# Dealing the projections, transposes and bursts of a cross-attention step to other slots and PSUM banks

## The chip, the core and the metric

The kernel runs on one NeuronCore of a Trainium2 chip. The metric is the device time of one execution in microseconds (us). TensorE (PE) multiplies and transposes into PSUM, which has eight banks; VectorE (DVE) and ScalarE (ACT) read PSUM; GpSimd (POOL) works on SBUF; SyncE (SP) issues all DMAs, in program order, on one queue that 16 DMA engines serve. Each engine runs its own instruction stream in order and waits for the others by semaphores.

## The reference

A gated cross-attention layer and a gated mixture-of-experts feed-forward layer, for 32 batches of 100 query tokens, 361 context tokens, 256 channels and 16 heads of 16:

```
x = x + tanh(g_xattn) * attention(layernorm(x), ctx)      # softmax(Q K^T / 4) V, then Wo, with biases
x = x + tanh(g_ffn)   * moe(layernorm(x))                 # 8 experts, top 2 in one of 2 groups, sigmoid router,
                                                          # relu^2, plus a shared expert of 512
```

The scores, and what the router picks, need more than one pass of reduced precision: the kernel splits fp32 numbers into parts (hi and lo, or three bf16 parts) and adds up the products.

## The kernel before, in words

Phase 1 does attention as a software pipeline over batches. A step (`step(bl, bv, bm, be, bf)`) works on five batches at once: `bl` (three ahead) gets its K and Q projections, `bv` its V projection, `bm` its row maxima, `be` its scores, exps and product with V, and `bf` (one behind) its division, output projection and residual. `phase1` runs three steps at the start, a loop of three steps each, and the last ones written out. Phase 2 is the feed-forward layer; the change doesn't touch it.

Each engine's step is a loop over 16 slots, `for i in range(H)`. The constants at the head of the file say which piece stands in which slot, so they set the order on PE, ACT and DVE; a few pieces stand behind the loop. In a slot, PE does one row score for the next head (`row_scores`, L907: 100x361 into one of two row banks), of which DVE takes the negative maximum (`negmax`, L710). In twelve of the slots PE also does one unit of scores (`scores`, L974: four heads by 128 keys, into one of two score banks), of which ACT makes the exps (`exp_unit`, L557). Units of exps are multiplied with V in two bursts of six units (`times_v`, L987). Both pairs of banks are double buffers: row score h waits for the maximum h - 2, score unit u for the exp u - 2.

The other pieces share three PSUM banks, D0, D1 and D2. Before, they are: K's two halves (`k_proj`, L924; slots 0 and 3; D0 and D1), each evicted twice by ACT (kf and kp, L562 and L563); the transposes of pv (L997, slot 2, D2), which DVE divides into att0 (slot 3), to which POOL adds a bias; the transposes of xn (L936, slot 5, D2) and Q (L945, slot 7, D2); the transposes of att (L1006, slot 6, D0) and the output projection (L1015, slot 8, D1), from which DVE makes x2; behind the loop the transpose of the 16 maxima (`max_transpose`, L1023, D0) and V's three tiles (`v_proj`, L963; D2, D1, D2), each evicted by ACT (vs, L616).

K and Q are split into bf16 parts and go through DRAM to be laid out anew. DVE makes `kr` (slot 7) and POOL from it the last part of `kp`; SP writes kscr (L379) and qscr (L381) in the step of `bl`, and in the next step, where the batch is `bv`, reads them back into `ks` (three DMAs, L367) and `qs` (six, L370). The maxima are two more rows of `qs`: DVE copies the transposed maxima to `mrow` in two operations (hi and the rest), and SP sends both rows (L388) at its step's end. Scores of the next step wait for them (`m_in`). On SP a step's order is: context and x of the batch ahead (ctx_raw, xl), ks, qs, xr, kscr, qscr, x2scr, the two rows of mrow. On POOL it is: rstd, att's bias, two parts of kp, the parts of qp, ctx_lo, xb. ACT makes ctx_hi from ctx_raw in slot 14 (`SPLIT_AT`); POOL makes ctx_lo from both, and the next step's K needs it.

Of the kernel before, what the change touches and what calls it, by code (L numbers as in the profile page):

```python
# [32 lines left out]
SKP = SK + 1  # L33
# [64 lines left out]
def at_start(b):  # L98
    return isinstance(b.n, int) and b.n == 0
# [19 lines left out]
def build(nc, x, ctx_t, g_x, g_f, wq, bq, wk, bk, wv, bv, wo, bo, gate_t, gate_b, up_t, down_t, sup_t, sdown_t, out):  # L119
# [4 lines left out]
    with ExitStack() as ctx:  # L124
# [138 lines left out]
        ROW_BANK, SCORE_BANK, PV_BANK, D0, D1, D2 = (0, 1), (2, 3), 4, 5, 6, 7  # L263

# [36 lines left out]
        FIRST_SLOTS = {3: 0, 7: 1}  # L301
# [13 lines left out]
        def _(sp):  # L315
# [39 lines left out]
            def step(bl, bv, bm, be, bf):  # L355
# [84 lines left out]
        def _(gp):  # L440
# [26 lines left out]
            def step(bl, bv, bm, be, bf):  # L467
                if bl is not None:
                    b = bl.buf
                    make_rstd(meanvar[:, b, 1:2], vareps[:, b:b + 1], rstd[:, b:b + 1], SQ, 1,  # L470
                              meanvar_ready, vareps_ready, rstd_ready, bl.n + 1)
                if bf is not None:
# [3 lines left out]
                if bl is not None:  # L476

                    gp.wait_ge(k_ready, 2 * bl.n + 2)
                    nc.gpsimd.tensor_tensor(kp[:, b, 1], kf[:], kp[:, b, 0], ALU.subtract).then_inc(k_chain, 1)
# [11 lines left out]
                if be is not None:  # L491
                    gp.wait_ge(xr_in[be.buf], (be.round + 1) * 16)
                    wait(gp, x2_ready, be.n - 2)

                    wait(gp, x2_out[be.buf], be.round * 16)
                    nc.gpsimd.tensor_tensor(xb[:, be.buf], xr[:, be.buf], gbo[:], ALU.add).then_inc(xb_ready, 1)
# [38 lines left out]
        def _(act):  # L535
# [23 lines left out]

            def split_first(full, part, bank, bias, done):  # L560
# [6 lines left out]
            def step(bl, bv, bm, be, bf):  # L567
                for i in range(H):
                    if not (bl or bv or bm or be) and i in FIRST_SLOTS:
                        slot((0, 0, 0), (1, 1, 0), FIRST_SLOTS[i])  # L570
                    if be is not None and 2 <= i < 2 + UNITS:
                        exp_unit(be, i - 2)
                    if bl is not None and i in K_AT:
                        half = K_AT.index(i)
                        act.wait_ge(k_mm, 2 * bl.n + half + 1)
                        wait(act, kp_ready, bl.n)
                        wait(act, kscr_out[bl.buf], bl.round * 16)
                        split_first(kf[:, half], kp[:, bl.buf, 0, half], psum[:, (D0, D1)[half], 0:SK],
                                    bk_s[:, half:half + 1], k_ready)
# [5 lines left out]
                    if bf is not None and i == ATT_AT:  # L585
                        act.wait_ge(att_t_mm, bf.n + 1)
                        wait(act, o_mm, bf.n)
                        nc.scalar.activation(att_t[:], psum[:, D0, 0:CI * SQ].rearrange("p (c q) -> p c q", c=CI),
# [592 lines left out]
```

## Time and profile before

| | before |
|---|---|
| median of 3 runs | 812.74 us (810.57 to 816.42) |
| profiled execution | 812.14 us, span 810.3 us |
| busy share of the span | PE 91%, PE weight loads 78%, DVE 68%, ACT 63%, POOL 49% |
| chain that ended last | PE 63%, DVE 17%, issue 6%, DMA 5%, ACT 4%, SP's queue 3% |
| granted TensorE clock, mean | 0.967 |
| HBM | 71.39 MB read, 29.21 MB written |

The span is the time from the first to the last instruction. Busy time of PE is modelled from pipelined matmuls, so it says little on its own; the chain that ended last, followed back from the last instruction, gives to each piece the time that it added. "issue" is time for which the profile shows no cause. The attention phase takes about the first 557 us of the span.

### The profile page before, as it was taken

Reading aid. Unit: us, or ns where it says so; the run is one execution under the profiler, and the core shown is the slowest. Engines: PE = TensorE matmul, PEld = TensorE weight load, DVE = VectorE, ACT = ScalarE, POOL = GpSimd, SP = SyncE. Lnnn points to the kernel's source line nnn. Section 1 sums busy time; section 2 is a strip of 40 time slices with the busy share of each in tenths; the row PEclk is TensorE's granted clock in tenths of the full one; section 3 lists DMA queues with packets and bytes.
Section 4 is the critical chain, followed back from the end, with each engine's and each line's share of the span. In section 5 each row is a group of like instructions: output and inputs, shape, how many; then the busy total and the mean of one; then the engine's idle time right before and its main releaser. Section 6 shows DMA issues by size and latency. Waiting matters only on the chain.

```text
span 810.3 us, 24665 instructions
## 1 busy us (share of the span) xinstructions
PE 737.3 (91%) x8306; PEld 636.1 (78%) x8306; DVE 548.9 (68%) x1351; ACT 511.7 (63%) x1185; POOL 400.8 (49%) x451
## 2 busy tenths in 40 slices
PE   3689699999999999989999999978889999999997
PEld 3567588878878888877878787757788898989996
DVE  2466467766776776777677676665685958677675
ACT  3355567766776766667676766565565666575663
POOL 7454455554555555455555545212454546464543
PEclk8789899999999999999999999997999999999999
DMA  5999978887988888798788988600010110101000
GB/s 149 179 180 261 193 158 182 183 192 164 187 186 160 192 176 184 175 173 195 152 191 171 189 178 165 150 12 26 6 40 2 46 37 17 53 0 52 0 27 26
DMA packets 93617, 101.48 MB, mean 125 GB/s; under 512 B 35384, under 2 KB 86912, under 8 KB 90496
## 3 DMA queue, kind: packets, MB, share of 16 engines
q1 hardware_dynamic: 93572, 100.89, 57.0%
q8 instruction: 27, 0.44, 0.2%
q14 instruction: 18, 0.15, 0.1%
HBM read 71.39 MB, written 29.21 MB: 124 GB/s over the span
## 4 chain that ended last, share of the span: by engine, by line
PE 63%; DVE 17%; issue 6%; DMA 5%; ACT 4%; SPq 3%; POOL 2%; ACTq 0%; DVEq 0%; POOLq 0%
PE psum L987 9%; PE psum L1101 8%; PE psum L924 7%; PE psum L1087 7%; PE psum L907 7%; PE psum L974 7%; PE psum L963 7%; DVE negmax L710 5%; DMA qs<-mrow 4%; PE psum L1015 3%; PE psum L945 3%; ACT probs L557 3%; DVE probs L866 2%; PE psum L1074 1%; PE psum L997 1%
## 5 line engine op out<-in xcount | busy, mean ns | idle before, releaser
L710 DVE TENSOR_REDUCE negmax<-psum 100x1 f32<-100x361 f32 x512 | 257.3, 528 | 115.0 <-PE psum L907 112.7
L557 ACT ACTIVATE probs<-psum 128x400 f32<-128x400 f32 x384 | 180.4, 510 | 50.6 <-PE psum L974 48.1
L907 PE MATMUL psum<-ks,qs 96*100 96x361 bf16 x512 | 164.2, 332 | 17.8 <-DVE negmax L710 11.1
L512 POOL TENSOR_TENSOR sq_lo<-sq,sq_hi 128x512 fp32r<-128x512 f32 (+2 forms) x84 | 99.0, 1180 | 110.4 <-ACT sq_hi L659 110.4
L974 PE MATMUL psum<-qs,ks 98*128 98x100 bf16 x1536 | 133.9, 209 | 16.6 <-ACT probs L557 7.7
L974 PEld LDWEIGHTS psum<-qs,ks 98*128 98x128 bf16 x1536 | 99.6, 99 | 55.7 <-ACT probs L557 25.5
L866 DVE SCALAR_TENSOR_TENSOR probs<-psum,cw,probs 128x256 f32<-128x256 f32 x200 | 83.4, 476 | 55.9 <-PE psum L1101 55.4
L654 ACT ACTIVATE probs<-psum 128x512 f32<-128x512 f32 (+2 forms) x84 | 46.4, 553 | 73.5 <-PE psum L1087 73.2
L907 PEld LDWEIGHTS psum<-ks,qs 96*100 96x100 bf16 x512 | 63.8, 125 | 35.8 <-DVE negmax L710 29.2
L1101 PE MATMUL psum<-down_hi,sq_hi 128*128 128x256 f32 x300 | 85.9, 286 | 6.3 <-DVE probs L866 2.5
L464 POOL TENSOR_TENSOR ctx_lo<-ctx_raw,ctx_hi 128x722 fp32r<-128x722 f32 x31 | 49.5, 1596 | 72.5 <-ACT ctx_hi L539 72.5
L1101 PE MATMUL psum<-down_hi,sq_lo 128*128 128x256 f32 x300 | 85.3, 284 | 0.0
L1101 PE MATMUL psum<-down_lo,sq_hi 128*128 128x256 f32 x300 | 85.3, 284 | 0.0
L987 PE MATMUL psum<-probs,vs 128*32 128x100 f32 (+1 forms) x3072 | 81.7, 254 | 0.1
L987 PEld LDWEIGHTS psum<-probs,vs 128*32 128x32 f32 (+1 forms) x3072 | 67.1, 111 | 11.0 <-ACT probs L557 8.9
L562 ACT ACTIVATE kf<-psum,bk_s 128x361 f32<-128x361 f32 x64 | 36.0, 563 | 56.8 <-PE psum L924 56.8
L1101 PEld LDWEIGHTS psum<-down_hi,sq_hi 128*128 128x128 f32 x300 | 57.7, 192 | 11.7 <-issue 4.1
L963 PE MATMUL psum<-wv_hi,ctx_hi 128*128 128x256 f32 (+1 forms) x192 | 58.6, 305 | 6.6 <-ACT vs L616 5.4
L924 PE MATMUL psum<-ctx_hi,wk_hi 128*128 128x362 f32 x128 | 50.4, 394 | 11.8 <-DVE wk_lo L887 6.3
L616 ACT ACTIVATE vs<-psum 128x256 f32<-128x256 f32 (+1 forms) x96 | 36.7, 385 | 38.5 <-PE psum L963 38.5
L475 POOL TENSOR_TENSOR att<-att,bv_s 100x256 f32<-100x256 f32 x32 | 23.2, 725 | 76.4 <-DVE att L729 76.4
L482 POOL TENSOR_TENSOR kp<-kr,kp 128x722 bf16<-128x722 f32 x32 | 47.9, 1496 | 26.1 <-DVE kr L734 25.8
(129 smaller groups left out, 1732.5 us busy)
## 6 DMA issues: line engine op xcount, KB each, us to landing
kscr<-kp SPq DMA_DIRECT2D x32, 541.5 KB, 6.6
ks<-kscr SPq DMA_DIRECT2D x32, 541.5 KB, 6.8
ctx_raw<-in_ctx_t SPq DMA_DIRECT2D x32, 361.0 KB, 3.4
ks<-kscr SPq DMA_DIRECT2D x32, 361.0 KB, 7.8
qs<-qscr SPq DMA_DIRECT2D x192, 50.0 KB, 7.1
ks<-kscr SPq DMA_DIRECT2D x32, 180.5 KB, 8.8
qscr<-qp SPq DMA_DIRECT2D x32, 150.0 KB, 5.6
xl<-in_x SPq DMA_DIRECT2D x32, 100.0 KB
```

The lines of the kernel that those rows point to most:

```text
L464: nc.gpsimd.tensor_tensor(ctx_lo[:, b.buf, :, 0:SK], ctx_raw[:], ctx_hi[:, b.buf, :, 0:SK], ALU.subtract).then_inc(ctx_ready, 1)
L512: nc.gpsimd.tensor_tensor(sq_lo[:, j % 3, 0:n], sq[:, j % 2, 0:n], sq_hi[:, j % 3, 0:n], ALU.subtract).then_inc(lo_ready, 1)
L557: nc.scalar.activation(probs[0:KT, i], psum[0:KT, SCORE_BANK[i % 2], 0:HPU * SQ], ACT.Exp, scale=SCALE).then_inc(exp_ready, 1)
L710: nc.vector.tensor_reduce(negmax[:, h:h + 1], psum[0:SQ, ROW_BANK[h % 2], 0:SK], axis=AX_X, op=ALU.max, negate=True).then_inc(max_ready, 1)
L866: ins = nc.vector.scalar_tensor_tensor(out=y[:, p, t], in0=psum[:, bank + t // 2, (t % 2) * E:(t % 2 + 1) * E], scalar=cw[:, p, t, i - 1:i ...
L907: mm(psum[0:SQ, ROW_BANK[h % 2], 0:SK], qs[0:ROWS, b.buf, h], ks[b.buf][0:ROWS, h * SK:(h + 1) * SK], start=True, stop=True).then_inc(row_ ...
L924: ins = mm(psum[:, (D0, D1)[half], 0:SKP], w, v, start=(i == 0), stop=(i == len(parts) - 1))
L963: ins = mm(psum[0:keys(t), (D2, D1, D2)[t], 0:E], v, w, start=(i == 0), stop=(i == len(parts) - 1))
L974: ins = mm(psum[0:KT, SCORE_BANK[u % 2], j * SQ:(j + 1) * SQ], ks[b.buf][0:MROWS, h * SK + t * KT:h * SK + (t + 1) * KT], qs[0:MROWS, b.bu ...
L987: ins = mm(psum[j * DV:(j + 1) * DV, PV_BANK, c * SQ:(c + 1) * SQ], vs[0:n, b.buf, t, c * HPU + j], probs[0:n, u, j * SQ:(j + 1) * SQ], st ...
L1087: ins = mm(psum[:, UP_BANK[j % 2], 0:n], w, v, start=(i == 0), stop=(i == len(parts) - 1))
L1101: ins = mm(psum[:, DOWN_BANK[(p + i) % 2] + t // 2, (t % 2) * E:(t % 2 + 1) * E], v[:, j % 3, at], w[:, j], start=(first and t % 2 == 0 an ...
```

## The change

The same pieces stand in other slots: both halves of K in slot 1, V's tiles in slots 2 and 6 and behind the loop, scores in slots 3 to 14 rather than 2 to 13, the pv transposes in slot 5, the division in slot 7, Q in slot 8, kr in slot 9, att's transposes and the first burst in slot 10, the output projection and the context's split in slot 12. K's halves use D0 and D2, V's tiles and att's transposes D1, pv and the output projection D0; the waits that guard the banks follow. On POOL, the first K difference and xb move ahead of att's bias. SP sends the first row of mrow as soon as it is made. The last steps' slots (`FIRST_SLOTS`, `FIRST_NORM_AT`) are moved accordingly. The core of the diff:

```diff
-K_AT, X_AT, Q_AT, SUM_AT, DIV_AT, ATT_AT, OUT_AT, KR_AT = (0, 3), 5, 7, 2, 3, 6, 8, 7
-SPLIT_AT = 14
-TIMES_V_AT = {9: 0, 15: 1}
+K_AT, X_AT, Q_AT, SUM_AT, DIV_AT, ATT_AT, OUT_AT, KR_AT = 1, 5, 8, 5, 7, 10, 12, 9
+SPLIT_AT = 12
+SCORES_AT, V_AT, XN_AT = 3, (2, 6), 3
+TIMES_V_AT = {10: 0, 15: 1}
 PER_BURST = UNITS // len(TIMES_V_AT)
-FIRST_LN_AT = 12
+FIRST_LN_AT, FIRST_NORM_AT = 12, 4
...
+        K_BANK = (D0, D2)
-        FIRST_SLOTS = {3: 0, 7: 1}
+        FIRST_SLOTS = {6: 0, 11: 1}
...
-                    sp.wait_ge(mrow_ready, bm.n + 1)
-                    for r in range(2):
+                    for r, done in ((0, mhi_ready), (1, mrow_ready)):
+                        sp.wait_ge(done, bm.n + 1)
                         sp.dma_start(qs[ROWS + r:ROWS + r + 1, bm.buf], mrow[:, r, :]).then_inc(m_in[bm.buf], 16)
...
+                if bl is not None:
+
+                    gp.wait_ge(k_ready, 2 * bl.n + 2)
+                    nc.gpsimd.tensor_tensor(kp[:, b, 1], kf[:], kp[:, b, 0], ALU.subtract).then_inc(k_chain, 1)
+                if be is not None:
+                    gp.wait_ge(xr_in[be.buf], (be.round + 1) * 16)
+                    wait(gp, x2_ready, be.n - 2)
+
+                    wait(gp, x2_out[be.buf], be.round * 16)
+                    nc.gpsimd.tensor_tensor(xb[:, be.buf], xr[:, be.buf], gbo[:], ALU.add).then_inc(xb_ready, 1)
                 if bf is not None:
                     gp.wait_ge(att0_ready, bf.n + 1)
                     wait(gp, att_t_mm, bf.n)
                     nc.gpsimd.tensor_tensor(att[:], att0[:], bv_s[:], ALU.add).then_inc(att_ready, 1)
...
+            def evict_v(b, t):
+                act.wait_ge(v_mm, NT * b.n + t + 1)
+                wait(act, pv_mm, UNITS * (b.n - 2))
+                nc.scalar.activation(vs[0:keys(t), b.buf, t, :, 0:D],
+                                     psum[0:keys(t), D1, 0:E].rearrange("p (h d) -> p h d", h=H),
+                                     ACT.Copy).then_inc(v_ready, 1)
+
...
-                    if be is not None and 2 <= i < 2 + UNITS:
-                        exp_unit(be, i - 2)
-                    if bl is not None and i in K_AT:
-                        half = K_AT.index(i)
-                        act.wait_ge(k_mm, 2 * bl.n + half + 1)
+                    if be is not None and SCORES_AT <= i < SCORES_AT + UNITS:
+                        exp_unit(be, i - SCORES_AT)
+                    if bl is not None and i == K_AT:
                         wait(act, kp_ready, bl.n)
                         wait(act, kscr_out[bl.buf], bl.round * 16)
-                        split_first(kf[:, half], kp[:, bl.buf, 0, half], psum[:, (D0, D1)[half], 0:SK],
-                                    bk_s[:, half:half + 1], k_ready)
+                        for half in range(2):
+                            act.wait_ge(k_mm, 2 * bl.n + half + 1)
+                            split_first(kf[:, half], kp[:, bl.buf, 0, half], psum[:, K_BANK[half], 0:SK],
+                                        bk_s[:, half:half + 1], k_ready)
+                    if bv is not None and i in V_AT:
+                        evict_v(bv, V_AT.index(i))
...
-                    if bl is not None and h == 2:
+                    if bl is not None and h == XN_AT:
...
-                    wait(pe, v_ready, upto(NT, b.n - 2, 2))
-                    if static(b.n) and b.n <= 1:
-                        wait(pe, k_ready, 2 * b.n)
+                    wait(pe, q_ready, b.n)
...
-                    ins = mm(psum[:, (D0, D1)[half], 0:SKP], w, v, start=(i == 0), stop=(i == len(parts) - 1))
+                    ins = mm(psum[:, K_BANK[half], 0:SKP], w, v, start=(i == 0), stop=(i == len(parts) - 1))
...
-                wait(pe, att0_ready, b.n - 3)
-                if static(b.n) and b.n <= 3:
-                    wait(pe, v_ready, NT * (b.n - 1))
-                    wait(pe, q_ready, b.n)
+                pe.wait_ge(k_ready, 2 * b.n + 2)
...
             def v_proj(b, t):
-                if t == 0:
-                    wait(pe, q_ready, upto(1, b.n + 2))
-                    if static(b.n) and b.n + 1 >= B:
-                        pe.wait_ge(att0_ready, b.n - 2)
-                elif t == 1:
-                    wait(pe, x2_ready, b.n - 2)
-                    if static(b.n) and b.n <= 2:
-                        pe.wait_ge(k_ready, 2 * b.n + 4)
-                else:
-                    pe.wait_ge(v_ready, NT * b.n + 1)
+                wait(pe, v_ready, NT * b.n + t)
+                if t == 0 and at_start(b):
+                    pe.wait_ge(consts, N_CONST)
+                    pe.wait_ge(wkv_lo_ready, 2)
+                if t == len(V_AT):
+                    wait(pe, att_t_ready, b.n - 2)
...
             def pv_transpose(b):
                 pe.wait_ge(pvt_ready, b.n + 1)
-                wait(pe, v_ready, upto(NT, b.n + 3))
-                if static(b.n) and b.n + 2 >= B:
-                    pe.wait_ge(att0_ready, b.n)
-                for c in range(H // HPU):
-                    ins = nc.tensor.transpose(psum[0:SQ, D2, c * 128:(c + 1) * 128], pvt[:, c * SQ:(c + 1) * SQ], ident[:])
-                ins.then_inc(pvt_mm, 1)
-
-            def att_transpose(b):
-                pe.wait_ge(att_ready, b.n + 1)
                 wait(pe, k_ready, upto(2, b.n + 4, 1))
                 if static(b.n) and b.n + 4 >= B:
                     pe.wait_ge(mrow_ready, upto(1, b.n + 2))
+                for c in range(H // HPU):
+                    ins = nc.tensor.transpose(psum[0:SQ, D0, c * 128:(c + 1) * 128], pvt[:, c * SQ:(c + 1) * SQ], ident[:])
+                ins.then_inc(pvt_mm, 1)
+
+            def att_transpose(b):
+                pe.wait_ge(att_ready, b.n + 1)
+                wait(pe, v_ready, upto(NT, b.n + 3, 2))
                 for c in range(CI):
-                    ins = nc.tensor.transpose(psum[:, D0, c * SQ:(c + 1) * SQ], att[:, c * 128:(c + 1) * 128], ident[0:SQ, 0:SQ])
+                    ins = nc.tensor.transpose(psum[:, D1, c * SQ:(c + 1) * SQ], att[:, c * 128:(c + 1) * 128], ident[0:SQ, 0:SQ])
                 ins.then_inc(att_t_mm, 1)
 
             def out_proj(b):
                 pe.wait_ge(att_t_ready, b.n + 1)
-                wait(pe, k_ready, upto(2, b.n + 4, 2))
-                if static(b.n) and b.n + 4 >= B:
-                    pe.wait_ge(v_ready, upto(NT, b.n + 2, 2))
+                pe.wait_ge(att0_ready, b.n + 1)
                 for c in range(CI):
-                    ins = mm(psum[0:SQ, D1, 0:E], att_t[:, c], wo_s[:, c], start=(c == 0), stop=(c == CI - 1))
+                    ins = mm(psum[0:SQ, D0, 0:E], att_t[:, c], wo_s[:, c], start=(c == 0), stop=(c == CI - 1))
                 ins.then_inc(o_mm, 1)
 
             def max_transpose(b):
                 pe.wait_ge(max_ready, H * (b.n + 1))
-                wait(pe, att_t_ready, b.n - 1)
-                if static(b.n) and (b.n <= 1 or b.n + 2 >= B):
-                    pe.wait_ge(k_ready, upto(2, b.n + 2, 1))
+                wait(pe, x2_ready, b.n - 1)
+                if static(b.n) and b.n <= 1:
+                    pe.wait_ge(k_ready, 2 * b.n + 5)
...
-                        k_proj(bl, K_AT.index(i))
+                    if be is not None and SCORES_AT <= i < SCORES_AT + UNITS:
+                        scores(be, i - SCORES_AT)
+                    if bl is not None and i == K_AT:
+                        for half in range(2):
+                            k_proj(bl, half)
...
+                    if bv is not None and i in V_AT:
+                        v_proj(bv, V_AT.index(i))
...
                 if bv is not None:
-                    for t in range(NT):
-                        v_proj(bv, t)
+                    v_proj(bv, len(V_AT))
```

Where ACT's work stands at the head of a step: rows of two steps that follow each other, before (L616 vs is a V tile's eviction, L562 kf and L563 kp the two evictions of a K half, L557 probs the exps, L583 xnt and L588 att_t those of the transposes).

```order
L616 ACTIVATE vs<-psum 128x16x16 x2
L616 ACTIVATE vs<-psum 105x16x16
L562 ACTIVATE kf<-psum,bk_s 128x361
L563 ACTIVATE kp<-psum,bk_s 128x361
L557 ACTIVATE probs<-psum 128x400 x2
L562 ACTIVATE kf<-psum,bk_s 128x361
L563 ACTIVATE kp<-psum,bk_s 128x361
L557 ACTIVATE probs<-psum 128x400 x2
L583 ACTIVATE xnt<-psum 128x200
```

And with the change, from the same place (L566 vs, L572 kf, L573 kp, L560 probs, L595 xnt):

```order
L566 ACTIVATE vs<-psum 105x16x16
L572 ACTIVATE kf<-psum,bk_s 128x361
L573 ACTIVATE kp<-psum,bk_s 128x361
L572 ACTIVATE kf<-psum,bk_s 128x361
L573 ACTIVATE kp<-psum,bk_s 128x361
L566 ACTIVATE vs<-psum 128x16x16
L560 ACTIVATE probs<-psum 128x400 x3
L595 ACTIVATE xnt<-psum 128x200
L560 ACTIVATE probs<-psum 128x400
L566 ACTIVATE vs<-psum 128x16x16
```

K's four evictions now stand together ahead of all exps, one V eviction ahead of the first exp and one behind the fourth; before, two exps stood between K's halves and all of V's evictions ahead of the step.

DVE's rows from slot 3 to the end of a step, before (L710 negmax is a row's maximum, L726 and L729 the division that gives att0, L734 kr, L738 x2, L754 and L756 mrow):

```order
L710 TENSOR_REDUCE negmax<-psum 100x1
L726 RECIPROCAL rden<-psum 100x16
L729 TENSOR_TENSOR att<-psum,rden 100x256
L710 TENSOR_REDUCE negmax<-psum 100x1 x4
L734 TENSOR_TENSOR kr<-kf,kp 128x722
L710 TENSOR_REDUCE negmax<-psum 100x1 x2
L738 SCALAR_TENSOR_TENSOR x<-psum,g_tanh,xb 100x256
L710 TENSOR_REDUCE negmax<-psum 100x1 x6
L754 CAST mrow<-psum 16x100
L756 TENSOR_TENSOR mrow<-psum,mrow 16x100
```

With the change, from slot 4 (L717 negmax, L733 and L736 the division, L741 kr, L745 x2, L761 and L763 mrow):

```order
L717 TENSOR_REDUCE negmax<-psum 100x1 x4
L733 RECIPROCAL rden<-psum 100x16
L736 TENSOR_TENSOR att<-psum,rden 100x256
L717 TENSOR_REDUCE negmax<-psum 100x1 x2
L741 TENSOR_TENSOR kr<-kf,kp 128x722
L717 TENSOR_REDUCE negmax<-psum 100x1 x4
L745 SCALAR_TENSOR_TENSOR x<-psum,g_tanh,xb 100x256
L717 TENSOR_REDUCE negmax<-psum 100x1 x2
L761 CAST mrow<-psum 16x100
L763 TENSOR_TENSOR mrow<-psum,mrow 16x100
```

kr stands behind ten of the sixteen maxima rather than eight, the division behind eight rather than four, and x2 ahead of the last two rather than the last six.

## Rows read from the trace of the kernel before

**Rows 1.** Busy time by stretch: us, then PE, PEld, DVE, ACT, POOL, PEclk, DMA, GB/s

```profile
102.90:480.39 377.49, 360.30 (x5067) 305.38 (x5066) 268.34 (x624) 263.42 (x648) 201.28 (x241) 1.00 0.84 179
309.72:322.72 13.00, 12.42 (x193) 10.20 (x193) 10.34 (x25) 9.77 (x24) 7.36 (x9) 1.00 0.96 211
322.72:325.30 2.58, 2.58 (x22) 2.58 (x21) 0.78 (x3) 1.16 (x3) 1.04 (x2) 1.00 0.14 26
```

**Rows 2.** Chain that ended last, in order of time: start us, us, what

```profile
102.90 0.18 PE psum L1023
...
306.70 2.19 PE psum L963 x18
...
309.04 0.99 PE psum L924 x6
310.03 0.31 PE psum L907 x2
310.34 0.44 PE psum L997 x4
310.78 0.18 PE psum L974 x4
...
311.35 1.07 PE psum L924 x6
...
313.35 0.51 ACT probs L557
...
313.91 0.35 PE psum L974 x4
...
314.42 0.17 PE psum L1006 x2
...
314.93 0.87 PE psum L945 x8
...
316.14 0.86 PE psum L1015 x4
...
317.35 1.17 PE psum L987 x48
...
319.98 0.55 DVE negmax L710
...
322.10 0.18 PE psum L1023
...
480.39 0.18 PE psum L1023
```

**Rows 3.** Timeline of ACT, DVE and POOL in that step: start, us, engine, line

```profile
308.92 0.39 ACT L616 ACTIVATE vs<-psum 105x256 f32<-105x256 f32 x1 [0.33 <-PE psum L963]
310.07 0.56 ACT L562 ACTIVATE kf<-psum,bk_s 128x361 f32<-128x361 f32 x1 [0.76 <-PE psum L924]
...
314.91 0.90 DVE L734 TENSOR_TENSOR kr<-kf,kp 128x722 f32<-128x722 f32 x1
...
315.89 1.55 POOL L482 TENSOR_TENSOR kp<-kr,kp 128x722 bf16<-128x722 f32 x1 [0.89 <-DVE kr L734]
```

**Rows 4.** Timeline of SP's queue, the DMA issues of that step

```profile
317.60 0.42 SPq L379 DMA_DIRECT2D kscr<-kp  x1
...
322.88 1.16 SPq L388 DMA_DIRECT2D qs<-mrow  x2
...
325.61 1.25 SPq L367 DMA_DIRECT2D ks<-kscr  x3
326.96 3.47 SPq L370 DMA_DIRECT2D qs<-qscr  x6
```

**Rows 5.** DMA issues of the whole run: count, KB each, median us to landing

```profile
kscr<-kp SPq DMA_DIRECT2D x32, 541.5 KB, 6.6
...
qs<-qscr SPq DMA_DIRECT2D x192, 50.0 KB, 7.1
```

**Rows 6.** Landing of the max rows, line L388 by itself

```profile
DMA to landing us min/median/max: 1.6/2.2/5.3
```

More of the change, by code:

```diff
@@ L490, in step @@
                     context_lo(bl + 1)
[L491 to L496, printed above, removed]
             def ln(g, p, k, part):
@@ L598, in step @@
                                         bq_s[:, half:half + 1], q_ready if half else None)
-                    if bl is not None and i == (K_AT[1] + 1 if at_start(bl) else SPLIT_AT) and not at_end(bl):
+                    if bl is not None and i == (K_AT + 1 if at_start(bl) else SPLIT_AT) and not at_end(bl):
                         context_hi(bl + 1)
@@ L612, in step @@
                 if bv is not None:
-                    for t in range(NT):
-                        act.wait_ge(v_mm, NT * bv.n + t + 1)
-                        wait(act, pv_mm, UNITS * (bv.n - 2))
-                        nc.scalar.activation(vs[0:keys(t), bv.buf, t, :, 0:D],
-                                             psum[0:keys(t), (D2, D1, D2)[t], 0:E].rearrange("p (h d) -> p h d", h=H),
-                                             ACT.Copy).then_inc(v_ready, 1)
+                    evict_v(bv, len(V_AT))
             def weights_hi_part(n):
@@ L962, in v_proj @@
                 for i, (v, w) in enumerate(parts):
-                    ins = mm(psum[0:keys(t), (D2, D1, D2)[t], 0:E], v, w, start=(i == 0), stop=(i == len(parts) - 1))
+                    ins = mm(psum[0:keys(t), D1, 0:E], v, w, start=(i == 0), stop=(i == len(parts) - 1))
                 ins.then_inc(v_mm, 1)
@@ L992, in pv_transpose @@
                 pe.wait_ge(pvt_ready, b.n + 1)
-                wait(pe, v_ready, upto(NT, b.n + 3))
-                if static(b.n) and b.n + 2 >= B:
-                    pe.wait_ge(att0_ready, b.n)
+                wait(pe, k_ready, upto(2, b.n + 4, 1))
+                if static(b.n) and b.n + 4 >= B:
+                    pe.wait_ge(mrow_ready, upto(1, b.n + 2))
                 for c in range(H // HPU):
-                    ins = nc.tensor.transpose(psum[0:SQ, D2, c * 128:(c + 1) * 128], pvt[:, c * SQ:(c + 1) * SQ], ident[:])
+                    ins = nc.tensor.transpose(psum[0:SQ, D0, c * 128:(c + 1) * 128], pvt[:, c * SQ:(c + 1) * SQ], ident[:])
                 ins.then_inc(pvt_mm, 1)
@@ L1032, in step @@
                         pv_transpose(bf)
-                    if be is not None and 2 <= i < 2 + UNITS:
-                        scores(be, i - 2)
-                    if bl is not None and i in K_AT:
-                        k_proj(bl, K_AT.index(i))
+                    if be is not None and SCORES_AT <= i < SCORES_AT + UNITS:
[3 more added lines that the diff above has]
+                            k_proj(bl, half)
                     if bm is not None and i + 1 < H:
@@ L1054, in step @@
                 if bv is not None:
-                    for t in range(NT):
-                        v_proj(bv, t)
+                    v_proj(bv, len(V_AT))
             def ln(g, p, k, part):
```

16 lines of the change are left out of this document (5 added, 11 removed).

## The prediction

> **What bounds the kernel now.** I read the page first (PE busy nine tenths, two thirds of the chain on it), then the stages, then the chain of waits inside one step, then the DMA issues of the same step.
>
> The stage that matters is the loop over batches. From one max transpose (L1023) at 102.90 us to the one at 480.39 lie 24 steps, so a step takes 377.49/24 = 15.73 us [rows 1, 2]. In that stretch TensorE runs at a granted clock of 1.00, its upper level of 2.4 GHz; DVE is busy 268.34/24 = 11.2 us a step, ACT 11.0, POOL 8.4 [rows 1]. None of these three fills a step.
>
> The chain over one step gives PE's own need [rows 2]: the max transpose 0.18, three V tiles 2.19, sixteen row-score matmuls of 0.155 (2.48), the K halves 0.99 + 1.07, four transposes of pv 0.44, twelve score groups of 0.18 (2.16), the transposes of xn and att 0.17 each, Q 0.87, out projection 0.86, two times-V bursts of 1.17. The sum is **13.92 us**. The other 1.8 us of a step are stalls, and the chain shows them in two places: scores that wait for an exp standing behind K's evictions on ACT (the 0.51 ahead of the group at 313.91, which then takes 0.35 rather than 0.18, since an emptied pipeline costs 0.17 to refill), and the late slots, where a slot holds only 0.34 of PE work but a 0.55 DVE maximum (319.98). Meanwhile DVE and ACT idle at the step's end, while PE does V.
>
> The DMA engines are the second candidate. They are 0.96 busy at 211 GB/s for 13.0 us, then 0.14 busy for 2.6 us [rows 1]: about 13 us of queue work a step, with one hole.
>
> **The change, part by part.** No matmul, eviction or transfer is added or removed; all are dealt to other slots. Laying the same durations in the new order, counted from a step's first row score and with no stall: slot 0 ends at 0.31 (two row scores), slot 1 at 2.53 (both K halves), slot 2 at 3.41 (V tile of 0.73), slots 3 and 4 at 3.75 and 4.08, slot 5 at 5.03 (pv and xn transposes), slot 6 at 6.09 (V tile), 7 at 6.43, 8 at 7.63 (Q), 9 at 7.97, 10 at 9.64 (att transpose, burst), 11 at 9.98, 12 at 11.17 (out projection), 13 at 11.51, 14 at 11.84, 15 at 13.01 (burst), max transpose 13.19, last V tile 13.92. So PE alone gives 13.92, if everything it asks for is there in time. The heavy slots now stand between the thin ones, so I check the places where it could wait.
>
> - *Exps after K.* K half 0 is done at 1.3; four evictions of 0.56 [rows 3] end at 3.6 at the latest, V tile 0's of 0.39 at 4.0, the first exp (0.51) at 4.5. Scores of unit 2, which need that bank, stand at 4.52. Just in time: 0, or 0.17 for a refill. This is where the largest stall of before goes; the pv transposes hide it, and without that cover it would be 0.44 more.
> - *Late slots.* Slots 9 to 14 now hold 0.17 + 1.17 + 0.86 of heavy work beside six exps and six maxima of 0.55. The maxima, with kr 0.90 and x2, fit into the 5.4 us between 7.63 and 13.01, and so do the exps of 0.51 with the evictions of Q and att and ctx_hi. Cost 0. The last exp must wait for ctx_hi in slot 12, but ends about 0.4 ahead of the burst's last units.
> - *ctx_hi in slot 12 instead of 14.* POOL's ctx_lo, whose consumer K moved up from slots 0 and 3 to slot 1 only, follows earlier, about 1 us ahead of it. Cost 0.
> - *POOL.* The first K difference and xb move ahead of att's bias add. att0 is made at slot 7 (about 6.5) and wanted at 8.3; the two in front are through by 5.7. Cost 0.
> - *Banks.* V's three tiles and att's transposes take turns on D1. V tile 0 is evicted by 4.0 and tile 1 begins at 5.4; tile 1 is evicted at 6.5 and att's transpose begins at 8.3. Cost 0.
> - *The max rows (m).* This is the cost I do expect. SP sends them after DVE's two mrow operations, and the next step's first scores wait for them. Cover from max transpose to scores was 2.19 + 0.15 + 0.99 + 0.31 + 0.44 = 4.1; now it is 0.73 + 0.31 + 2.06 + 0.31 + 0.73 = 4.14, the same. Splitting the wait starts the first row's issue about 0.3 earlier. But kr moves from slot 7 to 9: DVE starts it near 7.5, 0.90 and POOL's 1.55 follow [rows 3], so kscr, the step's biggest write, is issued near 10.0, only 3.1 before the max transpose. Before it was 322.10 - 317.60 = 4.5 [rows 2, 4]. Before, the queue fell idle at 322.72, 5.1 after kscr's issue [rows 1, 4]. With the same backlog that would be 15.1 now; m, issued near 13.5 and behind it, lands 2.2 later [rows 6], at 17.3. The first scores stand at 13.92 + 3.41 = 17.33. Before, m landed near 323.46 + 2.2 = 325.7 (its second issue taken 0.58 after the first) and the scores stood at 322.10 + 0.18 + 4.1 = 326.4: a slack of 0.7 becomes zero. Lower bound: m comes by its own latency, cost 0 (or, on the other side, a gain by the 0.3). Upper bound: m follows kscr by the 8.1 of before (325.7 - 317.60), lands at 18.1, cost 0.8 + 0.17. Landings scatter from 1.6 to 5.3 around 2.2 [rows 6]; with no slack I take half the steps as late by about 1 us plus the refill, **0.6 us a step**.
> - *The loads of K and Q.* SP waits for kscr's landing before it loads ks, then qs; row scores two steps on need both. 10.0 + 6.6 + (326.96 + 3.47 - 325.61, less one issue: 4.3 to 4.8) + 7.1 [rows 4, 5] is 28 to 28.5 for two steps, 14.0 to 14.25 each: just under what the other terms give. Cost 0 while landings stay at these medians.
>
> The step becomes 13.92 + 0.6 = 14.5. Gain 24 x (15.73 - 14.5) = 29.5 us. Eight more steps lie outside this stretch, bounded by 0 and 8 x 1.2 = 9.8: I take 2.5, the two full steps that follow 480.39, and nothing for start-up, where transfers set the pace, and the last steps, in which less K and Q work means less cover for m. The FFN behind keeps its order. Sum: 29.5 + 2.5 = 32 off the profiled execution's 812.1 (span 810.3 and 1.8 around it; the median is 0.6 higher): **780 us**.
>
> **A rule weighed.** The row says that the queue is full for 13 of every 15.6 us [rows 1]. The Trainium skill ("Perfetto Trace Analysis", Identifying the Most-Contended Engine) would judge DMA by its share of HBM's bandwidth and not by occupancy; at 179 of the page's 358 GB/s it has half to spare. By that rule the 0.6 falls away and the time is that of the first rival. I go by the row, since 0.96 at 211 GB/s is what this mix of transfers reaches.
>
> **Rivals.**
> 1. *PE alone sets the step (13.92).* m and the loads come by their own latency. For it: slack everywhere above, and the hole of 2.6 us in the queue. 24 x 1.81 = 43 and 2 to 4 outside: 765 to 768.
> 2. *The queue takes over.* Steps shrink, the hole closes, landings lengthen as in the loaded ones (5.3 for m), and m or qs hold each step at 15.0 to 15.4. For it: 13.2 us of queue work a step (0.84 x 15.73). 24 x 0.5 = 12 to 18 saved and 1 or 2: 792 to 802.
> 3. *No change.* Evictions on one bank and exps behind V on ACT make PE wait in slots 3 to 10 as it did behind K: two waits of an eviction, 0.39 + 0.17 each, beside the 0.6, give 15.6 and 809. Against it: each eviction ends over 1 us ahead of D1's next use. The Trainium skill ("Perfetto Trace Analysis", Optimizing Tensor Performance) asks that independent matmul groups rotate through different banks, which here the change gives up for V. By that rule this rival holds.
> 4. *Slower.* m queues behind kscr at the longest landing of before in every step: second issue 1.36 after the max transpose, 5.3 to land, 6.7 against 4.3 of cover: 2.4 late, step 16.3, 24 x 0.6 = 14 more: 826. It decides once m lands 1.8 us behind its cover. Against it: such a step leaves the queue 3 us idle, which drains it.
>
> **Chances.** Forecast (steps of 14.2 to 14.9; 770 to 790) 0.50, rival 1 0.17, rival 2 0.18, rival 3 0.08, rival 4 0.07. The likeliest gives 780. From 765 (step 13.92) to 804 (15.4) the first three cases are held, 0.85. About 1% is what a measurement of this kernel can tell from no change: faster by over 1% (below 804.6) 0.85, within 0.08, slower 0.07.
>
> **What would show it.** Right: the period of the max transposes near 14.5, the granted clock still 1.00, ACT exp and DVE negmax almost gone from PE's releasers, and waits of the scores' line for qs<-mrow in perhaps half the steps, a few tenths to 1 us each. The idle hole of the queue should shrink from 2.6 to about 1 us. The first rival shows no such waits, the second shows them in nearly every step or row scores waiting for qs<-qscr, the third shows PE waiting for exp or vs. The prediction is wrong if kscr's issue stands well before or behind 10 us into the step, since m's landing hangs on it.

## The result and the profile after

| | before | after |
|---|---|---|
| median of 19 runs each | 815.0 us (807.24 to 818.52) | 806.86 us (802.51 to 817.53) |
| ratio | | 0.9916 [0.9889, 0.9942] |
| profiled execution, its span | 812.14 us, 810.3 us | 811.89 us, 809.5 us |

The change gains 0.84%, where 4% was predicted: within the 1% that the prediction called no change, and outside its range. The prediction was wrong. The ratio is that of the means, without one slow execution of after (817.53), so it is not quite that of the medians. (The profiled execution of after lies 5 us above its median; what follows compares the two traces.)

The stage first: the page's busy shares and chain of after, and the 24 steps between the same two max transposes as in [rows 1], which now lie at 107.78 and 479.33 (columns as there).

```profile
PE 719.6 (89%) x8306; PEld 636.8 (79%) x8306; DVE 576.1 (71%) x1351; ACT 514.2 (64%) x1185; POOL 406.4 (50%) x451
...
PE 62%; DVE 17%; DMA 8%; issue 6%; POOL 2%; SPq 2%; ACT 1%; DVEq 0%; POOLq 0%; ACTq 0%
```

```profile
107.78:479.33 371.55, 344.76 (x5068) 304.09 (x5065) 290.51 (x624) 265.58 (x648) 202.49 (x241) 1.00 0.87 181
```

The 24 steps take 371.55 us, 15.48 each on average; an undisturbed one takes 15.1 to 15.2, where 14.5 was predicted and 15.6 stood before. DVE has the same 624 instructions as in [rows 1], but is busy 22 us longer: 290.51 for 268.34. An engine that does the same work more slowly is the thing to look for. One line stands out, with 1.3 us more in each of the 24 steps: the normalisation xn (line L721 of before, L728 of after; columns: count, shortest/median/longest in ns):

```profile
L721 DVE TENSOR_SCALAR xn<-xl,meanvar,rstd x32: 403/414/417, 7.9 to 501.1; 100x256 f32<-100x256 f32 x32
```

```profile
L728 DVE TENSOR_SCALAR xn<-xl,meanvar,rstd x32: 411/1748/1757, 7.9 to 499.8; 100x256 f32<-100x256 f32 x32
```

The timeline of DVE and POOL in one step of after shows with whom it collides (start, us, engine, line):

```profile
178.75 1.66 DVE L728 TENSOR_SCALAR xn<-xl,meanvar,rstd 100x256 f32<-100x256 f32 x1
180.33 1.50 DVE L717 TENSOR_REDUCE negmax<-psum 100x1 f32<-100x361 f32 x3
...
178.80 1.47 POOL L477 TENSOR_TENSOR kp<-kf,kp 128x722 bf16<-128x722 f32 x1 [1.19 <-ACT kp L573]
...
180.91 0.36 PE L914 MATMUL psum<-ks,qs 96*100 96x361 bf16 x1 [0.85 <-DVE negmax L717]
```

xn and POOL's first K difference begin together, and xn ends (180.41) only when that has ended (180.27). The maximum that stands behind xn on DVE comes 1.25 us late, and PE's next row score stands idle for 0.85. The change put the two side by side: it moved K's halves to slot 1 and the difference to the front of POOL's step, and xn from slot 2 to slot 3.

The waits of PE in the same 24 steps (us in all, times, longest), and the landing of the max rows (m) over the whole run, 3.1 for 2.2 in [rows 6]:

```profile
PE psum L972 <- DMA qs<-mrow: 12.1, 15, 1.6
PE psum L914 <- DVE negmax L717: 10.9, 16, 1.0
PE psum L972 <- issue: 3.6, 1, 3.6
```

```profile
DMA to landing us min/median/max: 1.6/3.1/5.6
```

Taken at face value, m costs 12.1 us here and the stretched xn, through the maxima, 10.9. The experiments show that this reading is wrong.

Where the missing time is (span, us):

| stretch | before | predicted | after | missing |
|---|---|---|---|---|
| start to the first of the two max transposes | 102.9 | 102.9 | 107.8 | 4.9 |
| 24 steps | 377.5 | 348.0 | 371.6 | 23.6 |
| from there to the end | 329.9 | 327.4 | 330.2 | 2.8 |

Of the 23.6, some 17 are the undisturbed steps (24 x 0.7) and 5.9 one step of 21.05, below.

### The profile page after: what moved, and what is told of

It is laid out like the page before. It is cut to its first block, busy times and chain, and to the rows that moved or that the text cites. A ratio compares the mean times of both kernels' runs of the same rounds, so it can differ in the third digit from the quotient of the medians.

```text
span 809.5 us, 24678 instructions
## 1 busy us (share of the span) xinstructions
PE 719.6 (89%) x8306; PEld 636.8 (79%) x8306; DVE 576.1 (71%) x1351; ACT 514.2 (64%) x1185; POOL 406.4 (50%) x451
## 4 chain that ended last, share of the span: by engine, by line
PE 62%; DVE 17%; DMA 8%; issue 6%; POOL 2%; SPq 2%; ACT 1%; DVEq 0%; POOLq 0%; ACTq 0%
PE psum L985 9%; PE psum L914 8%; PE psum L1097 8%; PE psum L972 7%; PE psum L1083 7%; PE psum L929 6%; PE psum L961 5%; DMA qs<-mrow 4%; PE psum L947 3%; DVE negmax L717 3%; PE psum L1009 3%; DVE probs L873 2%; DVE xn L728 2%; DMA qs<-qscr 2%; DMA ctx_raw<-in_ctx_t 1%
## 5 line engine op out<-in xcount | busy, mean ns | idle before, releaser
L717 DVE TENSOR_REDUCE negmax<-psum 100x1 f32<-100x361 f32 x512 | 252.3, 525 | 83.0 <-PE psum L914 81.1
L560 ACT ACTIVATE probs<-psum 128x400 f32<-128x400 f32 x384 | 176.5, 507 | 44.1 <-PE psum L972 41.8
L914 PE MATMUL psum<-ks,qs 96*100 96x361 bf16 x512 | 156.1, 326 | 24.5 <-DVE negmax L717 17.4
L972 PEld LDWEIGHTS psum<-qs,ks 98*128 98x128 bf16 x1536 | 101.7, 100 | 52.6 <-issue 23.5
L914 PEld LDWEIGHTS psum<-ks,qs 96*100 96x100 bf16 x512 | 64.6, 127 | 32.6 <-DVE negmax L717 23.6
L477 POOL TENSOR_TENSOR kp<-kf,kp 128x722 bf16<-128x722 f32 x32 | 50.3, 1570 | 48.2 <-ACT kp L573 48.2
L487 POOL TENSOR_TENSOR att<-att,bv_s 100x256 f32<-100x256 f32 x32 | 27.4, 855 | 83.6 <-DVE att L736 83.6
L572 ACT ACTIVATE kf<-psum,bk_s 128x361 f32<-128x361 f32 x64 | 36.1, 564 | 48.5 <-PE psum L929 48.5
L961 PE MATMUL psum<-wv_hi,ctx_hi 128*128 128x256 f32 (+1 forms) x192 | 65.6, 342 | 0.0
L1097 PEld LDWEIGHTS psum<-down_lo,sq_hi 128*128 128x128 f32 x300 | 57.7, 192 | 2.4
```

The costliest lines, as they stand in the source:

```text
L560: nc.scalar.activation(probs[0:KT, i], psum[0:KT, SCORE_BANK[i % 2], 0:HPU * SQ], ACT.Exp, scale=SCALE).then_inc(exp_ready, 1)
L717: nc.vector.tensor_reduce(negmax[:, h:h + 1], psum[0:SQ, ROW_BANK[h % 2], 0:SK], axis=AX_X, op=ALU.max, negate=True).then_inc(max_ready, 1)
L914: mm(psum[0:SQ, ROW_BANK[h % 2], 0:SK], qs[0:ROWS, b.buf, h], ks[b.buf][0:ROWS, h * SK:(h + 1) * SK], start=True, stop=True).then_inc(row_ ...
L961: ins = mm(psum[0:keys(t), D1, 0:E], v, w, start=(i == 0), stop=(i == len(parts) - 1))
L972: ins = mm(psum[0:KT, SCORE_BANK[u % 2], j * SQ:(j + 1) * SQ], ks[b.buf][0:MROWS, h * SK + t * KT:h * SK + (t + 1) * KT], qs[0:MROWS, b.bu ...
L1097: ins = mm(psum[:, DOWN_BANK[(p + i) % 2] + t // 2, (t % 2) * E:(t % 2 + 1) * E], v[:, j % 3, at], w[:, j], start=(first and t % 2 == 0 an ...
```

## The experiments

Two theories stood against each other. **Collision:** xn beside POOL's difference sets the step. **Queue:** the DMA queue's work (0.87 of every step) makes m, and behind it K and Q, late: rival 2 of the prediction.

The runs came in three groups, each with executions of before beside it (medians 808.72, 810.52 and 811.1, in the order of the groups, where the result above has 815.0). Each ratio is to the before of its group, so runs of different groups, and after (0.9916), are better compared by ratio than by time. Steps are read from one trace of each kernel.

**Moving xn away from POOL's difference.**

```diff
-SCORES_AT, V_AT, XN_AT = 3, (2, 6), 3
+SCORES_AT, V_AT, XN_AT = 3, (2, 6), 1
```

> The changed kernel, with xn made in slot 1 rather than 3 (one number), so that it ends before POOL's first K difference begins. Theory A, xn and POOL's operation exclude each other (in the profile of the change xn took 1.72 us in the mean, 0.41 before, and ends when POOL's operation ends): xn is back at 0.41, PE's wait of 0.9 to 1.1 us for negmax in slot 5 is gone, the period of clean steps falls from 15.15 to 14.0 to 14.4 us, the time from about 807 to 778 to 790. Rival B, the landing of the max rows sets the step (scores start 0.13 us after it in nearly every step): xn is short, but the period stays at 15.0 to 15.2 and the time at 802 to 808.

Measured: 795.7 us, ratio to before 0.9849 [0.9821, 0.9877]. xn is short again by its source line:

```profile
L728 DVE TENSOR_SCALAR xn<-xl,meanvar,rstd x32: 411/413/416, 7.9 to 483.0; 100x256 f32<-100x256 f32 x32
```

The 24 steps, between the same two max transposes, take 362.03 / 24 = 15.08 each:

```profile
103.12:465.15 362.03, 341.51 (x5065) 303.60 (x5065) 260.68 (x624) 263.52 (x648) 201.28 (x240) 1.00 0.89 186
```

Of PE's waits in them, those for the maxima are gone, and those for m have grown:

```profile
PE psum L972 <- DMA qs<-mrow: 17.2, 16, 2.0
```

Some steps take 13.98 to 14.1, as the sum of PE's own work said, but others 15 to 17.6, and the time lies between the ranges of the two theories. The collision is real; without it 9.5 of the 23.6 us missing in these steps come back, and the queue stands behind it.

**The same collision taken away from POOL's side:** POOL's order of before in the changed kernel (the first K difference behind att's bias, xb last).

> The changed kernel with POOL's order of before (att's bias ahead of the first K difference, xb last); xn stays in slot 3. POOL's K difference then starts near 6.6 + 0.7 = 7.3 us into the step, long after xn. Theory A: xn 0.41 without being moved, period 14.1 to 14.6, kscr's issue some tenths later than with xn early, 780 to 793. Rival B: period 15.0 to 15.3, 803 to 810. If xn stays at 1.7 with POOL idle beside it, theory A falls.

Measured: 813.93 us, ratio 1.0055 [1.003, 1.0081]. By its source line xn is short here too, though it stands in slot 3, which names POOL's difference as the other party:

```profile
L728 DVE TENSOR_SCALAR xn<-xl,meanvar,rstd x32: 403/403/1752, 7.9 to 504.7; 100x256 f32<-100x256 f32 x32
```

But the kernel is no faster than before, and the ranges of both theories are missed. The collision did not go, it moved: POOL's difference now runs beside `kr` on DVE, in all of the 24 steps. kr by its line, in after (steps of the loop) and here (whole run; mean ns in the last place but one):

```profile
L741 DVE TENSOR_TENSOR kr<-kf,kp 128x722 f32<-128x722 f32 x25 | 22.5, 901 | 0.0
```

```profile
L741 DVE TENSOR_TENSOR kr<-kf,kp 128x722 f32<-128x722 f32 x32 | 67.4, 2105 | 6.5 <-ACT kp L573 6.5
```

kr takes 2.1 us for 0.90, the last part of kp and with it kscr come later (12.5 us into the step in the median for 11.4, counted from its first row score), m lands 3.8 us after its issue in the median for 3.1, PE waits 20.3 us for it, and the steps take 15.76.

**Is m's wait a cost in the changed kernel?** Left out: the scores use the 96 rows without the maxima and do not wait for m, which is still made and sent.

```diff
-                if u == 0:
-                    pe.wait_ge(m_in[b.buf], (b.round + 1) * 32)
...
-                    ins = mm(psum[...], ks[b.buf][0:MROWS, ...], qs[0:MROWS, b.buf, h], start=True, stop=True)
+                    ins = mm(psum[...], ks[b.buf][0:ROWS, ...], qs[0:ROWS, b.buf, h], start=True, stop=True)
```

> The changed kernel (xn in slot 3, 806.9 us) with the same left out: no maxima in the scores and no wait for m. If the stretched xn holds PE by itself, the steps stay at 13.92 plus the about 1.1 us that DVE's stretched xn (1.72 for 0.41, less some cover) costs, 14.9 to 15.1, and the time at 798 to 804. If m's wait and xn's add up in the steps of 15.2, the steps fall to 14.5 or less and the time to below 792.

Measured: 798.84 us, ratio 0.9825 [0.9754, 0.9897]. The 24 steps (columns as in [rows 1]) take 369.59 for 371.55:

```profile
107.88:477.47 369.59, 343.30 (x5069) 304.09 (x5066) 290.07 (x624) 264.73 (x648) 202.08 (x241) 1.00 0.88 182
```

What else is gained lies outside them (the pause behind the loop, below, is not there). PE's longest wait of the stretch:

```profile
PE psum L914 <- DVE negmax L717: 22.7, 24, 1.0
```

This settles the reading of the waits: 12.1 for m and 10.9 for the maxima were 23.0 together, and without m the maxima take 22.7, in 24 waits for 24 steps. m's 12.1 us cost at most 2. The scores that waited for it stand ahead of a row score that would have waited for the stretched xn anyway. In the changed kernel the collision sets the undisturbed steps also where no score waits for m.

**And with xn in slot 1?** The same left out there.

> From the kernel with xn in slot 1 (795.7 us). Left out: the scores use the 96 rows of K and Q without the two rows of maxima, so no maximum is subtracted and the scores no longer wait for m; m is still made and sent. This takes off exactly the wait for m. If m alone holds the steps above PE's own 13.92, they fall to 13.95 to 14.1 and the time to 768 to 773. If the queue holds them by other transfers too, the row scores wait for ks or qs instead, the steps stand at 14.5 to 15 and the time at 782 to 795.

Measured: 781.86 us, ratio 0.9615 [0.9546, 0.9685]. The 24 steps take 352.96 / 24 = 14.71, at a DMA share of 0.95:

```profile
104.75:457.71 352.96, 342.73 (x5068) 304.25 (x5064) 260.83 (x624) 261.57 (x648) 200.91 (x240) 0.99 0.95 189
```

Here m does cost: 0.37 of the 15.08, or 0.5 if the loop's third step, which has a pause (below) in both, is left out. Of what is left above 14.1, some 5 us in all are that pause, and row scores now wait for the reload of Q, which they did not with m:

```profile
PE psum L914 <- DMA qs<-qscr: 4.2, 9, 1.1
```

**Half of K read back** (from xn in slot 1): work taken from the queue, nothing from any engine. Left out: for the loop's batches only the first 8 heads' K columns are reloaded.

```diff
-                        sp.dma_start(ks[bv.buf][lo * D:(lo + n) * D, 0:H * SK], kv[0:n * D]).then_inc(ks_in[bv.buf], 16)
+                        cols = H * SK if static(bv.n) else H // 2 * SK
+                        sp.dma_start(ks[bv.buf][lo * D:(lo + n) * D, 0:cols], kv[0:n * D, 0:cols]).then_inc(ks_in[bv.buf], 16)
```

> From the kernel with xn in slot 1 (795.7 us; its steps 14.0 to 17, mean 15.08). Left out: for the batches of the loop only the first 8 heads' columns of K are read back into ks, so the later heads score with old K; all else runs. The three ks loads are 133 of the 313 us that the packets of 360 us of the changed kernel took on 16 engines, so a step's queue work falls from some 13.2 to 10.5 us. If the queue's work is what makes the max rows (m) late, m lands in under 3 us, the steps fall to 14.0 to 14.2 and the time to 766 to 776. If m's lateness is latency and not backlog, the steps stay near 15 and the time at 790 to 797. If the pause of PE in step 6 (3.6 us of issue in the changed kernel) is a code packet that stands behind data on the queue, it shrinks too; if it is the code's own latency, it stays.

Measured: 772.85 us, ratio 0.9512 [0.9441, 0.9584]. The steps take 338.53 / 24 = 14.11, most of them 13.98 to 14.06, and PE's waits for m are down to 1.2 us in two steps. From issue to landing m takes 2.6 us in the median, where it took 3.5 with all of K:

```profile
DMA to landing us min/median/max: 1.6/2.6/5.3
```

The stretch by busy time:

```profile
102.93:441.46 338.53, 337.36 (x5069) 302.31 (x5065) 260.54 (x624) 261.94 (x648) 201.36 (x241) 1.00 0.64 160
```

The queue's work falls by 4.4 us a step (0.89 x 15.08 less 0.64 x 14.11), more than the 2.7 expected.

**Control: half of K in the kernel before.**

> The kernel before, and left out, as in the run with half of K: for the batches of the loop only the first 8 heads' columns of K are read back into ks. A control. If the kernel before was bound by its slots (exps behind K, maxima in the late slots) and not by the queue, as the prediction says, its steps stay at 15.55 to 15.65 and the time within 0.5% of before; the few steps of 15.8 to 16.9 may go, some 4 us. If less traffic made PE, DVE or POOL faster by itself, or if the queue bound that kernel too, its steps fall to 15 or less and the time to below 798.

Measured: 808.06 us, ratio 0.9976 [0.9942, 1.001]; 375.35 / 24 = 15.64 for 15.73. Less traffic makes nothing faster by itself, and the queue did not bound that kernel. What PE still waits for there are maxima (5.7 us in the 24 steps) and exps (5.0), the two stalls that the prediction named.

**Moving the work within the step.** From xn in slot 1: kscr in two DMAs, two of its three parts as soon as they are made.

```diff
+                    sp.wait_ge(k_chain, bl.n + 1)
+                    sp.dma_start(out[:, 0:2], kp[:, bl.buf, 0:2]).then_inc(kscr_out[bl.buf], 16)
                     sp.wait_ge(kp_ready, bl.n + 1)
+                    sp.dma_start(out[:, 2:3], kp[:, bl.buf, 2:3]).then_inc(kscr_out[bl.buf], 16)
```

> From the kernel with xn in slot 1 (795.7 us). kscr is written in two DMAs: parts 0 and 1 (361 KB) as soon as the first K difference is done, about 7 us into the step behind SP's loads, part 2 (180 KB) where all three stood. The work of the queue is the same and its largest write starts about 3 us earlier. If m waits for the backlog that kscr's late issue leaves, m lands a us or more earlier and the steps fall to 14.3 to 14.6: 778 to 786. If the queue is simply full (13.2 us of packets in a 14 us step), moving the work within the step gains nothing: 792 to 798.

Measured: 796.42 us, ratio 0.981 [0.9739, 0.9881]; 362.68 / 24 = 15.11. No gain from starting two thirds of kscr's write earlier: PE's waits for m stay (16.5 us for 17.2). Next xn in slot 1 and kr in slot 7, so that all of kscr comes about 1 us earlier:

> xn in slot 1 and kr back in slot 7, so kscr should be issued about 0.9 us earlier in the step (near 9 rather than 10). Theory A with the prediction's term for m: m lands up to 0.9 us earlier, if the scores waited for it the step loses that, at most 0.3 to 0.5 us a step, 2 to 10 us faster than with xn early alone. If the queue is bound by work rather than by when kscr comes, no difference (within 2 us).

Measured: 793.56 us, ratio 0.98 [0.9756, 0.9845]; 361.47 / 24 = 15.06. PE's waits for m fall to half:

```profile
PE psum L972 <- DMA qs<-mrow: 8.8, 13, 1.3
```

But undisturbed steps take 14.34 to 14.5 rather than 14.0, and the chain puts that on the edit itself: kr now stands right behind the division on DVE, beside POOL's addition of att's bias (1.3 us for 0.73, in every step), and an undisturbed step runs through the division and kr to the maximum behind them. A longer step also gives the queue more time, so the run does not show what an earlier kscr alone is worth.

**m on another queue.** ACT's queue sends m, with xn in slot 1; SP no longer waits for m, so the next step's loads go out earlier.

> xn in slot 1, and the two max rows are sent by ACT's queue behind pv's eviction, not by SP's; SP no longer waits for them, so its next loads are issued about 1.5 us earlier. Theory A with the prediction's term for m (they land late because they stand behind kscr and qscr in one queue): from max transpose to landing 2.5 to 3.2 us rather than 4, the scores no longer start on the landing, period 13.9 to 14.2, 5 to 10 us faster than with xn early alone. If m's landing is late because the DMA engines themselves are full, whichever queue: landing still about 4 us after the max transpose and no gain over xn early alone.

Measured: 890.3 us, ratio 1.1046 [1.0972, 1.112]. Neither expectation held: m lands 7.2 us after its issue in the median and 11.1 at the longest, and PE waits 67.8 us for it. Whether ACT's queue or the loads now ahead of m do this was not separated.

**Less work, nothing left out.** From xn in slot 1: x is not loaded a second time (xr, but for the first batch); POOL makes xb from xl, last in its step.

```diff
-                    gp.wait_ge(xr_in[be.buf], (be.round + 1) * 16)
...
-                    nc.gpsimd.tensor_tensor(xb[:, be.buf], xr[:, be.buf], gbo[:], ALU.add).then_inc(xb_ready, 1)
...
+                if bv is not None and not (static(bv.n) and bv.n == 0):
+                    gp.wait_ge(xl_in[bv.buf], (bv.round + 1) * 16)
+                    wait(gp, x2_ready, bv.n - 2)
...
+                    nc.gpsimd.tensor_tensor(xb[:, bv.buf], xl[:, bv.buf], gbo[:], ALU.add).then_inc(xb_ready, 1)
```

> From the kernel with xn in slot 1 (795.7 us), all of the computation kept: x is not loaded a second time as xr (but for the first batch); POOL adds the bias to xl, as its last operation of a step, behind x2. That takes 100 KB from a step's some 2.7 MB, by the rows of its packets (1 KB each, 0.069 us, 100 of them on 16 engines) 0.43 us of the 13.2 us of queue work. If the steps of that kernel (mean 15.0) are set by the full queue, they fall by about as much or somewhat more, to 14.4 to 14.6, and the time to 782 to 788. If the queue's length were not what counts, 793 to 798.

Measured: 785.37 us, ratio 0.9701 [0.9653, 0.9748], the fastest kernel that computes everything. The steps take 354.53 / 24 = 14.77, 0.31 less than with xr for 0.43 of queue work less by the expectation's count, and above the 14.4 to 14.6 expected; the time is in its range. The edit also moves xb to the end of POOL's step and takes one issue from SP's; what these add was not separated. PE's wait for m falls from 17.2 to:

```profile
PE psum L978 <- DMA qs<-mrow: 9.8, 12, 1.6
```

With kr in slot 7 on top of it:

> The same with kr in slot 7 rather than 9, so that kscr is issued about 1 us earlier. With the queue no longer quite full the earlier issue may count: 0 to 6 us below the kernel with xr left out alone. If only the sum of the queue's work counts: the same within 2 us.

Measured: 790.28 us, ratio 0.973 [0.9678, 0.9782]: no gain again. PE's waits for m fall from 9.8 to 5.1 us, and undisturbed steps take 14.34, as in the other kernel with kr in slot 7.

## Why the prediction was wrong, by its own steps

**The order of the pieces and PE's own need: right.** The sum gave 13.92 a step; with collision and backlog away the steps take 13.98 to 14.06. Exps behind K, late slots, ctx_hi, banks: each was put at 0, and together they are worth at most 0.1. The rule behind rival 3, that matmul groups should rotate through PSUM banks (the Trainium skill, "Perfetto Trace Analysis", Optimizing Tensor Performance), is not borne out as a cost here: the steps of 14.0 have V's tiles on one bank.

**"POOL. The first K difference and xb move ahead of att's bias. Cost 0": the step that failed first.** It asked when POOL's results are due, and not what runs on DVE at that moment. The rows of before could not show the price, since xn never met the difference there (403 to 417 ns). xn takes 1.75 for 0.41 us and ends with POOL's operation. The collision as the cause is shown from both sides (xn moved: xn is short; POOL's operation moved: xn is short and kr, which it now meets, long). Its price is 15.2 less 14.1: 1.1 us a step. The Trainium skill ("SBUF — State Buffer", Who interferes with whom) states such a rule: DVE and GpSimd share a pair of SBUF ports as an exclusive lock, and of a GpSimd operation that reads SBUF and a DVE operation with two SBUF inputs or in a two-port mode (which it says tensor_scalar, xn's kind, can enter) the one that comes second waits for the whole of the first. The trace agrees in the length of xn; in the order it does not decide, since by its records xn begins 0.05 us ahead of POOL's operation and is held all the same. That the collision works by this lock, no run tested.

**m, "0.6 us a step": m was late, as foreseen, and the size too small.** With the collision out of the way, m and what follows it hold the step at 15.08 rather than 14.11, so 1.0. The prediction assumed that m alone would be late, by scatter, and hung it on the time of kscr's issue. The runs don't show that time to count: two thirds of kscr sent earlier gained nothing, and with kr in slot 7 it was not separated from a longer step. What they show to count is the sum: the queue's work, 0.89 x 15.08 = 13.4 us, nearly fills a step of 14, and then other transfers are late too: with m's wait gone, row scores wait for Q's reload and the step still takes 14.71. "Cost 0 while landings stay at these medians" for the loads of K and Q failed likewise. This is rival 2, which gave 792 to 802; xn in slot 1 runs at 795.7. (At rival 2's own upper step, 15.4, its sum saves 8 us and not 12, so its range should have run to 804.) That after's steps of 15.2 fall into rival 2's 15.0 to 15.4 as well is chance, since there the collision sets them.

**The two do not add up.** Mean steps, the one with the pause left out: both, as in after, 15.24; without m's wait 15.21; without the collision 15.00; without the collision and with less to reload 14.08. Each cost hides the other, so the first one taken away seems to be worth little.

**The rule weighed: the row decides.** By HBM's share of its bandwidth (the Trainium skill, "Perfetto Trace Analysis", Identifying the Most-Contended Engine) the queue had half to spare, and without the collision the step should have been PE's own. Taking 4.4 us of work from a queue at 186 GB/s took 0.97 off the step. The occupancy row was the one to go by.

**Start-up, "nothing": 4.9 us lost, most of them to the same collision.** Ahead of the loop xn meets POOL's difference in four batches and takes 1.60 to 1.75 us, and the first time it stands on the chain that ended last:

```profile
39.78 1.52 DVE xn L728
```

In the eight kernels with xn in slot 1 the first of the two max transposes comes at 101.6 to 104.8 us (103.1 with nothing else changed, 102.9 in before); in the three with xn in slot 3 it comes at 106.3 to 107.9. What looks like the cause is not it: both K halves now stand in slot 1 and wait for a context that is still in flight, and then run at the lower clock, PE having done 0.51 us of work in 6.4. Windows of the wait and of K (granted clock third from the end):

```profile
28.00:34.40 6.40, 0.51 (x2) 0.17 (x2) 1.17 (x1) 1.46 (x5) 3.74 (x5) 0.83 0.93 200
34.48:38.47 3.99, 3.99 (x13) 3.89 (x14) 1.52 (x6) 1.02 (x2) 0.74 (x2) 0.50 0.70 142
```

The clock is 0.50 there, the level of 1.2 GHz, and K's twelve matmuls fill 3.99 us rather than 2.06. But with xn in slot 1 K waits just so and fills 3.99 us too (34.20 to 38.19), and the 4.9 us are all but gone.

**Two steps with a pause, not foreseen: 9.5 us.** In the third step of the loop, and in one behind it, PE stops in the middle of work for which everything is there. Chain of waits of after, then the granted clock behind the pause:

```profile
149.19 1.17 PE psum L985 x48
150.37 0.20 PE psum L972 x2
150.56 3.57 issue
154.14 0.26 PE psum L972 x2
...
521.53 1.91 issue
```

```profile
154.10:159.00 4.90, 4.86 (x70) 3.85 (x70) 2.52 (x5) 2.60 (x5) 1.59 (x1) 0.65 0.33 66
```

The first step takes 21.05 for 15.2, since PE comes back at a clock of 0.65 on average; the second takes 17.31, where it took 13.70 before. In both, a packet of a queue that carries instructions comes in during the pause (from the DMA queues' table of 151 to 153 us: packets, MB, share of 16 engines):

```profile
q8 instruction: 1, 0.02, 3.9%
```

By its record it starts at 151.4 and takes 1.25, and PE goes on 1.5 us after its end; at the second pause 1.3. With half of K the pause in the loop's third step is gone (14.66), while the one behind the loop, where K is loaded whole, is still there (3.01). Without m's wait in the changed kernel it is the other way round: 2.90 in the loop and none behind it. So the code alone does not fix the pauses; that the instructions stand behind data on the same DMA engines is possible, but not shown.

**The signs named in advance.** The granted clock stayed at 1.00, as foreseen. ACT's exps are gone from PE's releasers, but the maxima are not: that, and the period of 15.2, said that a step had failed. kscr's issue, at 11.3 to 11.5 into the step for the 10 foreseen, was the third sign; with xn in slot 1 it stands at 10.0 to 10.3 in the undisturbed steps.

## What to carry to other kernels

Before moving an operation of GpSimd, list what VectorE does from SBUF at the new time, not only when the result is due: here such a pair cost 1.3 us of an operation of 1.5. Moving the GpSimd operation back did not help either, since it met the next operation of VectorE. A queue that is busy for 0.84 of the old step can be the bound of the new one; here work removed from it helped, and starting part of a write earlier did not. And a wait in a profile has a price only if nothing stands behind it: m's 12.1 us were worth next to nothing until xn was moved, and then some half of what was left.

## What the runs showed of the hardware

- A VectorE tensor_scalar of 100x256 fp32 takes 0.41 us alone and 1.75 beside a GpSimd subtraction of 128x722, whose own time hardly changes (1.46 to 1.57), and a tensor_tensor of 128x722 goes from 0.90 to 2.1 beside the same; maxima read from PSUM beside the same operation keep their 0.5.
- 16 DMA engines serve this mix at 181 to 189 GB/s when 0.87 to 0.95 busy; in the one run that only dropped a transfer the step fell by 0.31 us for 0.43 of work.
- PE pauses 1.9 to 3.6 us, shown as "issue", with a 16 KB packet of an instruction queue whose record ends in the pause, 1.3 to 1.5 us before PE goes on, and runs at a mean granted clock of 0.63 to 0.65 in the 4.6 to 4.9 us behind it.
